# Three-layer cross network on one core: chunk 0's second factor loaded by DMA instead of picked by TensorE, two groups changing kind, and the start reordered

## The chip, the cores and the metric

The kernel runs on one core of one Trainium2 chip. The core has a matrix engine (TensorE, PE in the profile, its weight loads PEld), VectorE (DVE), ScalarE (ACT), GpSimd (POOL), SyncE (SP, which here only issues DMAs) and 16 DMA engines. The metric is device time of one execution in microseconds (us). Three runs of the kernel before gave 449.7 to 450.97 us, median 449.76.

## What is computed

```python
def _cin(x0, conv_params, split_flags):          # x0: (512, 32, 16)
    x = x0
    for (W, b), split in zip(conv_params, split_flags):
        h = x.shape[1]
        z = jnp.einsum('bhd,bmd->bhmd', x, x0).reshape(B, h * x0.shape[1], D)
        xk = jax.nn.relu(jnp.einsum('oc,bcd->bod', W, z) + b[None, :, None])
        if split:
            half = xk.shape[1] // 2
            x, xk = (xk[:, :half], xk[:, half:])
        else:
            x = xk
        results.append(xk)
    return jnp.sum(jnp.concatenate(results, axis=1), axis=2)

pooled = _cin(sparse_embed, [(W1, b1), (W2, b2), (W3, b3)], [True, True, False])
return pooled @ Wo.T + bo
```

All in float32. Each layer forms all products of its rows (32 in layer 1, 64 in layers 2 and 3) with the 32 input fields and contracts them with a weight of 128 output rows.

## The kernel before

**Tiling.** The 512 samples times 16 dimensions are 8192 columns, cut into 16 chunks of 512. A chunk passes through the three layers in successive iterations: iteration i works on layer 1 of chunk i, layer 2 of chunk i - 1 and layer 3 of chunk i - 2. A layer's products are tiles of 128 x 512, in groups of four tiles: layer 1 has one group, layers 2 and 3 four each. Each engine runs through the groups in one order, and a running number q counts them: q = 0 is layer 1 of chunk 0; iteration 1 has q = 1 to 4 (layer 2 of chunk 0) and q = 5 (layer 1 of chunk 1); iteration 2 has q = 6 to 9 (layer 3 of chunk 0), q = 10 (layer 1 of chunk 2) and 11 to 14 (layer 2 of chunk 1).

**A group's path.** DVE multiplies the factor in PSUM (`a_ps`, the layer's rows spread over 128 partitions, or `x_ps`, the fields) by the other factor in SBUF (`b_fac` for layers 2 and 3, `shifted` for layer 1) into `z`. Of a *split* group, some tiles are then rounded by ACT to a high part `zh`, POOL subtracts for the low part `zl` (for one tile in some groups DVE does, through `zx_ps`), and PE multiplies high part by high weights, high part by low weights and low part by high weights: three passes for a tile. The group's remaining tiles are *native*: PE multiplies `z` as plain f32 (two records in the trace for each matmul). Of a group whose number is in `NATIVE`, all four tiles are native, and ACT and POOL have nothing to do for it. `z`, `zh` and `zl` have three slots, so DVE may be three groups ahead.

**Between layers.** `x_to_sbuf` (ACT) takes a layer's first output rows from PSUM to `x_out`. From there the rows reach `a_ps` in two ways: for the first halves of chunk 0 (and, in two column halves, of layer 2's) by a matmul with `rep_sb` (`first_rows`, L906), otherwise by a DMA `a_rep<-x_sb` on SP's queue (`spread`) and an ACT copy (`a_to_psum`, L470). For layers 2 and 3, groups 0 and 1 of a layer use the first half of `a_ps`, 2 and 3 the second; the groups with even number use the first half of `b_fac`, the odd ones the second.

**The start.** SP issues its DMAs in the order of L418 to L440, each waiting for its conditions in that order. Chunk 0's `b_fac` isn't loaded: PE picks its rows out of the fields with eight matmuls (`pick_b`, L919), each into a PSUM bank of its own, and ACT copies each bank to `b_fac` (`b_from_psum`, L533). Because the banks are shared, PE's first layer (`first_layer`) and others wait for `b0_made`. ACT also rounds the weights to their high parts (`round_w`, L540) and POOL subtracts for their low parts (`split_w`, L647). ACT copies a later chunk's fields from `shifted` to `x_ps` in `x_to_psum` (L464).

Each engine has one in-order stream; the order is that in which the code calls.

Of the kernel before, what the change touches and what calls it, by code (L numbers as in the profile page):

```python
# [41 lines left out]
ACT = mybir.ActivationFunctionType  # L42
# [34 lines left out]
NATIVE = (0, 1, 2, 3, 4, 6)  # L77
NATIVE_CUT = 2
BSLOTS = 3
XSLOTS = 2  # L80
NAT1 = GT - SPLIT[1][0]
# [148 lines left out]
def cin_kernel(nc, xt, xb, x0, pick, rep, w1, w2, w3, cols, bo, out):  # L230
    with ExitStack() as ctx:
# [34 lines left out]
        pick_sb = w_raw[3][:, 0:2, :]  # L266
# [20 lines left out]
        def psum(name, shape):  # L287
# [25 lines left out]
        pick_loaded = sem("pick_loaded")  # L313
        rep_loaded = sem("rep_loaded")
        x0_half_ready = sem("x0_half_ready")
        b0_picked = sem("b0_picked")
        b0_made = sem("b0_made")
# [3 lines left out]
        b_half_loaded = {c: (sem(f"b{c}_loaded"), sem(f"b{c}_rest_loaded")) for c in range(1, HALVED)}  # L321
# [14 lines left out]
        pick_banks = ((zx_ps[:, 0, :], zx_ps[:, 1, :], x_ps[:], y_ps[3][:]),  # L336
                      (a_ps[:, 0, :], a_ps[:, 1, :], y_ps[2][:], zx_ps[:, 0, :]))
# [25 lines left out]
        def _(sp):  # L363
# [67 lines left out]
            spread(1, 0, (1,))  # L431
# [28 lines left out]
        def _(act):  # L460
# [68 lines left out]
            def b_from_psum(half):  # L529

                for j in range(GT * half, GT * half + GT):
                    act.wait_ge(b0_picked, j + 1)
                    nc.scalar.activation(b_fac[:, j * CH:(j + 1) * CH], pick_banks[half][j % GT], ACT.Copy  # L533
                                         ).then_inc(b0_made, 1)

# [10 lines left out]
            b_from_psum(0)  # L546
            b_from_psum(1)
# [4 lines left out]
            def body(i):  # L552
                here = {step[0]: (step, k) for k, step in enumerate(steps(i))}
                for pos in positions(i):
# [18 lines left out]
                    if i_is(i, 0):  # L573
                        if pos == 0:
                            first_results()
                            round_w(2, 0)
                            a_to_psum(2, 1, 0)
                            round_w(2, 1)
                        continue
                    if i_is(i, 1):  # L580
                        if pos == 3:
                            round_w(3, 0)
                        if pos == 4:
                            act.wait_ge(b0_made, 2 * GT)
                            x_to_psum(1)
                            round_w(3, 1)
# [52 lines left out]
        def _(pool):  # L639
# [13 lines left out]
            def body(i):  # L653
                for k, (pos, layer, g, q, e) in enumerate(steps(i)):
                    if i_is(i, 1) and pos == 4:
                        split_w(3, 0)
                        split_w(3, 1)
# [3 lines left out]
                    if not isinstance(q, int) or q >= RING:  # L661
# [4 lines left out]
                                            ).then_inc(zl_ready, 1)  # L666

# [3 lines left out]
        def _(dve):  # L671
# [53 lines left out]
            def product(i, step, k, held):  # L725
# [15 lines left out]
                else:  # L741
# [3 lines left out]
                    if layer == 2 and i_is(c, 0):  # L745
                        dve.wait_ge(b0_made, GT * (j + 1))
                    elif layer == 2 and isinstance(c, int) and c < HALVED:
# [127 lines left out]
        def _(pe):  # L875
            def first_layer(weights, tiles):
# [6 lines left out]
                pe.wait_ge(b0_made, GT)  # L883
# [29 lines left out]
            def pick_b(half):  # L913

                for r in range(GT):
                    if half and r == GT - 1:
                        pe.wait_ge(b0_made, 1)
                    rows = slice(Q * r, Q * r + Q)
                    nc.tensor.matmul(pick_banks[half][r], pick_sb[rows, half, :], shifted[rows, XREP * CH:XT * CH],  # L919
                                     start=True, stop=True).then_inc(b0_picked, 1)  # L920
# [150 lines left out]
```

## Time and profile before

| | |
|---|---|
| median of three runs | 449.76 us |
| profiled execution | 449.82 us, of it 448.0 us from first to last instruction |
| PE | 438.9 us busy (98%) |
| DVE | 421.0 us (94%) |
| POOL | 404.6 us (90%) |
| ACT | 330.2 us (74%) |
| chain that ended last | PE 86%, DVE 6%, issue 2%, ACT 2%, POOL 2%, DMA 1% |
| granted clock of PE | 1.00 |

Busy time counts from an instruction's start to its end as the profiler shows them; PE's matmuls overlap each other, so the distance of their starts tells their cost. The chain view follows the last instruction back to what released it and gives each piece its share of the time without overlaps.

### The profile page before, as it was taken

The numbers are of one execution on the slowest core, as the hardware profiler recorded it, in microseconds if no ns is written. First come the engines' busy times: TensorE is split into PE (matmuls) and PEld (weight loads), VectorE is DVE, ScalarE is ACT, GpSimd is POOL, SyncE is SP. The second block draws the span as 40 slices with busy tenths as digits, with TensorE's granted clock in tenths as the row PEclk, the third lists the DMA queues.
The fourth block names the chain that finished last, engine by engine and source line by source line (L and its number), as shares of the span: only waits on it lengthen the run. The fifth ranks groups of instructions, "written<-read, shape, count | busy, mean of one in ns | idle before, by whom it ended". The sixth has DMA issues, their size and how long they took to land.

```text
span 448.0 us, 5968 instructions
## 1 busy us (share of the span) xinstructions
PE 438.9 (98%) x1648; PEld 306.0 (68%) x1648; DVE 421.0 (94%) x405; ACT 330.2 (74%) x433; POOL 404.6 (90%) x148
## 2 busy tenths in 40 slices
PE   7897999999999999999999999999999999999998
PEld 3544677767777677777767777777777777776774
DVE  3759989999999999999999999999999999999997
ACT  4526788869688795968869687886968788685662
POOL 0354999999999999999999999999999999998995
PEclk9999999999999999999999999999999999999999
DMA  8919758576737275583727557273765824331100
GB/s 306 314 30 263 288 165 256 151 227 165 236 91 230 86 206 183 160 238 72 228 99 194 203 158 239 58 220 121 183 214 136 251 47 124 124 57 39 29 20 0
DMA packets 17441, 71.80 MB, mean 160 GB/s; under 512 B 2067, under 2 KB 2323, under 8 KB 13332
## 3 DMA queue, kind: packets, MB, share of 16 engines
q1 hardware_dynamic: 17140, 70.99, 53.8%
q10 hardware_dynamic: 288, 0.66, 0.5%
q8 instruction: 6, 0.10, 0.1%
q14 instruction: 7, 0.06, 0.0%
HBM read 55.38 MB, written 0.00 MB: 124 GB/s over the span
## 4 chain that ended last, share of the span: by engine, by line
PE 86%; DVE 6%; issue 2%; ACT 2%; POOL 2%; DMA 1%; SPq 0%; DVEq 0%; POOLq 0%
PE y_ps L990 22%; PE y_ps L999 16%; PE y_ps L979 15%; PE y_ps L981 15%; PE y_ps L985 8%; PE y_ps L1003 5%; DVE z L713 3%; PE y_ps L957 3%; POOL zl L664 2%; DMA w_raw<-pick_dram 1%; DVE a_rep L698 1%; ACT zh L561 1%; DVE zx_ps L713 1%; DVE zl L812 1%; PE a_ps L906 1%
## 5 line engine op out<-in xcount | busy, mean ns | idle before, releaser
L664 POOL TENSOR_TENSOR zl<-z,zh 128x1024 fp32r<-128x1024 f32 (+1 forms) x138 | 396.1, 2908 | 20.6 <-ACT zh L561 19.7
L713 DVE TENSOR_TENSOR z<-a_ps,b_fac 128x1536 f32<-128x1536 f32 (+3 forms) x135 | 245.3, 1823 | 12.7 <-PE a_ps L906 7.1
L561 ACT ACTIVATE zh<-z 128x1024 fp32r<-128x1024 f32 (+1 forms) x138 | 172.6, 1250 | 92.6 <-DVE z L713 92.2
L999 PE MATMUL y_ps<-zl,w_high 128*128 128x512 f32 x338 | 142.7, 518 | 1.9 <-POOL zl L664 1.9
L979 PE MATMUL y_ps<-zh,w_high 128*128 128x512 f32 x338 | 133.0, 394 | 0.6 <-ACT zh L561 0.6
L981 PE MATMUL y_ps<-zh,w_low 128*128 128x512 f32 x338 | 132.1, 391 | 0.0
L999 PEld LDWEIGHTS y_ps<-zl,w_high 128*128 128x128 f32 x338 | 63.1, 188 | 61.4 <-issue 49.1
L990 PE MATMUL y_ps<-z,w_raw 128*128 128x512 f32 x190 | 96.8, 591 | 0.0
L979 PEld LDWEIGHTS y_ps<-zh,w_high 128*128 128x128 f32 x338 | 63.5, 188 | 15.7 <-issue 1.7
L981 PEld LDWEIGHTS y_ps<-zh,w_low 128*128 128x128 f32 x338 | 63.5, 188 | 14.4 <-issue 0.2
L713 DVE TENSOR_TENSOR zx_ps<-a_ps,b_fac 128x512 f32<-128x512 f32 x89 | 61.3, 689 | 0.0
L812 DVE TENSOR_TENSOR zl<-zx_ps,zh 128x512 fp32r<-128x512 f32 x61 | 41.4, 679 | 0.0
L990 PEld LDWEIGHTS y_ps<-z,w_raw 128*128 128x128 f32 x190 | 35.7, 188 | 7.9
L470 ACT ACTIVATE a_ps<-a_rep 128x512 f32<-128x512 f32 x62 | 36.7, 593 | 2.0 <-DMA a_rep<-x_sb 2.0
L713 DVE TENSOR_TENSOR z<-x_ps,shifted 128x1024 f32<-128x1024 f32 x30 | 35.1, 1212 | 1.5 <-ACT x_ps L464 1.4
L519 ACT ACTIVATE results<-y_ps,cols_sb 64x512 f32<-64x512 f32 (+2 forms) x48 | 32.2, 673 | 5.8 <-PE y_ps L999 5.0
L567 ACT ACTIVATE zh<-zx_ps 128x512 fp32r<-128x512 f32 x61 | 35.7, 585 | 0.4
L990 PE MATMUL y_ps<-z,w_sum 128*128 128x512 f32 x60 | 28.2, 592 | 0.0
L508 ACT ACTIVATE x_sb<-y_ps,cols_sb 64x512 f32<-64x512 f32 x31 | 20.9, 675 | 6.0 <-PE y_ps L1003 3.9
L985 PE MATMUL y_ps<-zh,w_low 128*128 128x512 f32 x61 | 24.0, 394 | 0.0
L1003 PE MATMUL y_ps<-zl,w_high 128*128 128x512 f32 x61 | 23.9, 392 | 0.0
L985 PE MATMUL y_ps<-zh,w_high 128*128 128x512 f32 x61 | 23.9, 392 | 0.0
(75 smaller groups left out, 286.4 us busy)
## 6 DMA issues: line engine op xcount, KB each, us to landing
b_fac<-xb_dram SPq DMA_DIRECT2D x13, 2048.0 KB, 10.4
a_rep<-x_sb SPq DMA_DIRECT2D x62, 256.0 KB, 4.0
shifted<-xt_dram SPq DMA_DIRECT2D x15, 1024.0 KB, 6.9
b_fac<-xb_dram SPq DMA_DIRECT2D x4, 1024.0 KB, 10.4
shifted<-xt_dram SPq DMA_DIRECT2D x15, 256.0 KB, 7.9
shifted<-x_dram SPq DMA_DIRECT2D x2, 512.0 KB, 6.1
w_raw<-w_dram SPq DMA_DIRECT2D x1, 640.0 KB, 6.9
w_raw<-w_dram SPq DMA_DIRECT2D x1, 576.0 KB, 7.1
```

The lines of the kernel that those rows point to most:

```text
L470: nc.scalar.activation(a_ps[:, half, :], a_rep[layer][:, half, :], ACT.Copy).then_inc(a_in_psum[layer][half], 1)
L561: nc.scalar.activation(zh[:, slot, 0:end - native, :], z[:, slot, native:end, :], ACT.Copy).then_inc(zh_ready, 1)
L567: nc.scalar.activation(dve_part("high", pos, slot, end - native), zx_ps[:, ZX_BANK[pos], :], ACT.Copy).then_inc(zxh_ready, 1)
L664: nc.gpsimd.tensor_tensor(zl[:, slot, 0:end - native, :], z[:, slot, native:end, :], zh[:, slot, 0:end - native, :].bitcast(F32), ALU.subtract
L713: return nc.vector.tensor_tensor(dst, factor.unsqueeze(1).to_broadcast(list(dst.shape)), others, ALU.mult)
L812: nc.vector.tensor_tensor(low, zx_ps[:, ZX_BANK[pos], :], high.bitcast(F32), ALU.subtract).then_inc(zxl_ready, 1)
L979: nc.tensor.matmul(y, wh[layer][:, w, :], zh[:, slot, t, :], start=(g == 0 and t == 0), stop=False)
L981: nc.tensor.matmul(y, wl[layer][:, w, :], zh[:, slot, t, :], start=False, stop=False)
L985: mm = nc.tensor.matmul(y, weights[layer][:, x_weights, :], dve_part("high", pos, slot, x_part), start=False, stop=False)
L990: mm = nc.tensor.matmul(y, w_raw[layer][:, (natives + splits).index((g, t)), :], z[:, slot, t, :], start=False, stop=False)
L999: mm = nc.tensor.matmul(y, wh[layer][:, w, :], zl[:, slot, t, :], start=False, stop=end_here)
L1003: mm = nc.tensor.matmul(y, weights, dve_part("low", pos, slot, x_part), start=False, stop=last)
```

## The change

It has five parts.

- `pick_b`, `b_from_psum`, the `pick` input and the semaphores `b0_picked` and `b0_made` go. Chunk 0's `b_fac` is loaded by two DMAs of 1024 KB as for chunks 1 and 2, one before and one after the first part of w2. Five instead of two warm-up matmuls stand at the head of PE's stream.
- On SP, the spread of layer 2's second rows (`spread(1, 0, (1,))`) now stands ahead of the load of chunk 1's fields (`load_x(1)`) and of w3.
- `NATIVE` is (0, 1, 2, 6, 7) instead of (0, 1, 2, 3, 4, 6): groups 3 and 4 (layer 2 of chunk 0) become split, group 7 (layer 3 of chunk 0) becomes native.
- The replicate matmuls `first_rows` stand earlier on PE: that of layer 2's second column half after two of group 1's matmuls instead of ahead of all, that of layer 3 ahead of group 5's native tiles instead of behind them.
- ACT copies chunk 1's fields at position 1 of iteration 1, ahead of the roundings of groups 3 and 4; it rounds w2's second part before the copy of the spread rows; POOL makes w3's low parts after group 5.

```diff
-NATIVE = (0, 1, 2, 3, 4, 6)
+NATIVE = (0, 1, 2, 6, 7)
+WARM = 5
...
             load_x0(XREP, XT, fields_loaded)
-            sp.dma_start(pick_sb, pick).then_inc(pick_loaded, 16)
             load_x0(0, NATIVE_CUT, x0_loaded[0])
             load_x0(NATIVE_CUT, GT, x0_loaded[1])
+            sp.dma_start(cols_sb[:], cols).then_inc(cols_loaded, 16)
+            load_b_half(0, 0)
             sp.dma_start(rep_sb, rep).then_inc(rep_loaded, 16)
-            sp.dma_start(cols_sb[:], cols).then_inc(cols_loaded, 16)
             load_w(2, w2, 0)
+            load_b_half(0, 1)
             load_w(2, w2, 1)
+            spread(1, 0, (1,))
             load_x(1)
-            sp.wait_ge(b0_picked, 2 * GT)
             load_w(3, w3, 0)
             load_w(3, w3, 1)
-            sp.wait_ge(x_ready[1], 1)
-            spread(1, 0, (1,))
             load_x(2)
...
                         if pos == 0:
                             first_results()
                             round_w(2, 0)
+                            round_w(2, 1)
                             a_to_psum(2, 1, 0)
-                            round_w(2, 1)
                         continue
                     if i_is(i, 1):
                         if pos == 3:
                             round_w(3, 0)
+                        if pos == 1:
+                            x_to_psum(1)
                         if pos == 4:
-                            act.wait_ge(b0_made, 2 * GT)
-                            x_to_psum(1)
                             round_w(3, 1)
...
             def body(i):
                 for k, (pos, layer, g, q, e) in enumerate(steps(i)):
-                    if i_is(i, 1) and pos == 4:
-                        split_w(3, 0)
-                        split_w(3, 1)
...
+                if i_is(i, 1):
+                    split_w(3, 0)
+                    split_w(3, 1)
...
             pe.wait_ge(zeros_set, 1)
-            for _ in range(2):
+            for _ in range(WARM):
                 nc.tensor.matmul(y_ps[2][:], pooled3[:, 0:P], pooled3[:], start=True, stop=True)
-            pe.wait_ge(fields_loaded, 16)
-            pe.wait_ge(pick_loaded, 16)
-            pick_b(0)
-            pick_b(1)
...
                         if q == 1:
-                            pe.wait_ge(b0_made, 2 * GT)
-                            pe.wait_ge(z1_half_ready, 2)
-                            first_rows(1, columns[1], (x_ready[1], 1)).then_inc(a_in_psum[2][0], 1)
                             for t in range(GT):
+                                if t == 0:
+                                    pe.wait_ge(z1_half_ready, 2)
+                                if t == NATIVE_CUT:
+                                    first_rows(1, columns[1], (x_ready[1], 1)).then_inc(a_in_psum[2][0], 1)
                                 nc.tensor.matmul(y[:, columns[0]], weights[t], z[:, slot, t, columns[0]],
                                                  start=(t == 0), stop=False)
...
+                    if i_is(i, 1) and layer == 1:
+                        first_rows(2, slice(0, CH), (x_ready[2], 1)).then_inc(a_in_psum[3][0], 1)
                     if layer == 1:
                         pe.wait_ge(z_front_ready, c + natives_before(q))
                     for t in range(native):
                         mm = nc.tensor.matmul(y, w_raw[layer][:, (natives + splits).index((g, t)), :], z[:, slot, t, :],
                                               start=False, stop=False)
                     mm.then_inc(front_used, 1)
-                    if i_is(i, 1) and layer == 1:
-                        first_rows(2, slice(0, CH), (x_ready[2], 1)).then_inc(a_in_psum[3][0], 1)
```

How it moves the instructions, at three places. The lines of the changed kernel have other numbers (its L396 is L401 before, L386 is L391, L371 and L373 are L376 and L378, L403 is L408, L411 is L416, L458 is L464, L464 is L470, L527 is L540, L546 is L561, L888 is L906, L927 is L957, L949 is L979).

On SP, from the third x0 load to the load of w3; before:

```order
L422 DMA pooled<-rep_dram 128x128
L423 DMA cols_sb<-cols_dram 128x8
L408 DMA w_raw<-w_dram 128x1280
L408 DMA w_raw<-w_dram 128x768
L376 DMA shifted<-xt_dram 128x1x2048
L378 DMA shifted<-xt_dram 128x1x512
L408 DMA w_raw<-w_dram 128x1152
L408 DMA w_raw<-w_dram 128x896
L401 DMA a_rep<-x_sb 128x1x512
```

And in the changed kernel:

```order
L416 DMA cols_sb<-cols_dram 128x8
L386 DMA b_fac<-xb_dram 128x1x2048
L418 DMA pooled<-rep_dram 128x128
L403 DMA w_raw<-w_dram 128x1280
L386 DMA b_fac<-xb_dram 128x1x2048
L403 DMA w_raw<-w_dram 128x768
L396 DMA a_rep<-x_sb 128x1x512
L371 DMA shifted<-xt_dram 128x1x2048
L373 DMA shifted<-xt_dram 128x1x512
L403 DMA w_raw<-w_dram 128x1152
L403 DMA w_raw<-w_dram 128x896
```

Chunk 1's fields (the `shifted<-xt_dram` pair) moved from the fifth and sixth place to behind both halves of `b_fac`, all of w2 and the spread.

On ACT, from the outputs of layer 1 of chunk 0 to the rounding of group 5; before:

```order
L495 ACTIVATE results<-y_ps,cols_sb 64x256 x2
L540 ACTIVATE w_high<-w_raw 128x768
L470 ACTIVATE a_ps<-a_rep 128x512
L540 ACTIVATE w_high<-w_raw 128x768
L540 ACTIVATE w_high<-w_raw 128x896
L464 ACTIVATE x_ps<-shifted 128x512
L540 ACTIVATE w_high<-w_raw 128x896
L561 ACTIVATE zh<-z 128x1024
```

In the changed kernel:

```order
L489 ACTIVATE results<-y_ps,cols_sb 64x256 x2
L527 ACTIVATE w_high<-w_raw 128x768 x2
L464 ACTIVATE a_ps<-a_rep 128x512
L458 ACTIVATE x_ps<-shifted 128x512
L546 ACTIVATE zh<-z 128x1024
L552 ACTIVATE zh<-zx_ps 128x512
L527 ACTIVATE w_high<-w_raw 128x896
L546 ACTIVATE zh<-z 128x1536
L527 ACTIVATE w_high<-w_raw 128x896
L546 ACTIVATE zh<-z 128x1024
```

The roundings of groups 3 and 4 are new, and the copy of chunk 1's fields stands ahead of both.

On PE, group 5 (layer 1 of chunk 1) and the groups behind it; before, up to the high parts of group 7:

```order
L981 MATMUL y_ps<-zh,w_low 128x512
L990 MATMUL y_ps<-z,w_sum 128x512 x2
L906 MATMUL a_ps<-x_sb,pooled 128x512
L999 MATMUL y_ps<-zl,w_high 128x512 x2
L1003 MATMUL y_ps<-zl,wq 128x512
L957 MATMUL y_ps<-z,w_raw 128x512 x4
L979 MATMUL y_ps<-zh,w_high 128x512
```

In the changed kernel, up to the high parts of group 8:

```order
L951 MATMUL y_ps<-zh,w_low 128x512
L888 MATMUL a_ps<-x_sb,pooled 128x512
L962 MATMUL y_ps<-z,w_sum 128x512 x2
L969 MATMUL y_ps<-zl,w_high 128x512 x2
L973 MATMUL y_ps<-zl,wq 128x512
L927 MATMUL y_ps<-z,w_raw 128x512 x8
L949 MATMUL y_ps<-zh,w_high 128x512
```

The replicate matmul into `a_ps` stands ahead of the two native tiles, and groups 6 and 7 are eight native tiles in a row.

## Rows read from the trace of the kernel before

**Rows 1.** The page: busy us (share) and instructions; granted clock in 40 slices.
```profile
PE 438.9 (98%) x1648; PEld 306.0 (68%) x1648; DVE 421.0 (94%) x405; ACT 330.2 (74%) x433; POOL 404.6 (90%) x148
...
PEclk9999999999999999999999999999999999999999
```

**Rows 2.** Stretch: its length, busy PE, PEld, DVE, ACT, POOL, clock, DMA share, GB/s.
```profile
75.00:100.00 25.00, 25.00 (x98) 17.91 (x96) 25.00 (x25) 19.42 (x28) 24.69 (x10) 1.00 0.68 207
```

**Rows 3.** Chain that ended last, steady part: start us, length us, what.
```profile
92.88 1.72 PE y_ps L990 x4
...
119.28 1.72 PE y_ps L990 x4
```

**Rows 4.** Chain that ended last, first 60 us.
```profile
8.23 0.91 PE zx_ps L919 x2
...
18.40 12.03 PE y_ps L957 x32
...
39.83 3.50 POOL zl L664
...
44.56 0.23 PE y_ps L979
...
50.48 0.23 PE y_ps L979
```

**Rows 5.** PE's instructions: start, length, what, idle before and its releaser.
```profile
1.35 3.78 PE L924 MATMUL y_ps<-pooled 128*128 128x512 f32 x4 [1.35 <-POOL pooled L641]
...
43.37 0.96 PE L999 MATMUL y_ps<-zl,w_high 128*128 128x512 f32 x3 [1.45 <-POOL zl L664]
```

**Rows 6.** DVE's instructions in order, first 45 us.
```profile
7.43 0.69 DVE L713 TENSOR_TENSOR z<-shifted 128x512 f32<-128x512 f32 x1 [7.43 <-DMA shifted<-x_dram]
...
16.51 8.15 DVE L713 TENSOR_TENSOR z<-a_ps,b_fac 128x512 f32<-128x512 f32 x8 [1.45 <-PE a_ps L906]
...
34.15 4.02 DVE L713 TENSOR_TENSOR z<-a_ps,b_fac 128x1024 f32<-128x1024 f32 x3 [4.53 <-PE a_ps L906]
```

**Rows 7.** Single DMAs, by issue: w2 end, chunk 1's fields, w3 end, spread, chunk 2's.
```profile
w_raw<-w_dram SPq DMA_DIRECT2D x1, 384.0 KB, 7.4
...
shifted<-xt_dram SPq DMA_DIRECT2D x1, 256.0 KB, 9.3
...
w_raw<-w_dram SPq DMA_DIRECT2D x1, 448.0 KB, 7.8
...
a_rep<-x_sb SPq DMA_DIRECT2D x1, 256.0 KB, 3.6
...
shifted<-xt_dram SPq DMA_DIRECT2D x1, 256.0 KB, 7.9
```

In Rows 7 the columns are what is moved, the queue, the count, the size and the us from issue to landing.

**Rows 8.** SP's issues in order of time: start us, us, what.
```profile
3.75 0.91 SPq L408 DMA_DIRECT2D w_raw<-w_dram  x2
...
5.45 0.58 SPq L378 DMA_DIRECT2D shifted<-xt_dram  x1
9.16 0.82 SPq L408 DMA_DIRECT2D w_raw<-w_dram  x2
15.75 0.60 SPq L401 DMA_DIRECT2D a_rep<-x_sb  x1
...
17.05 1.20 SPq L378 DMA_DIRECT2D shifted<-xt_dram  x1
```

**Rows 9.** ACT's instructions in order, 21 to 23 us.
```profile
21.47 0.58 ACT L464 ACTIVATE x_ps<-shifted 128x512 f32<-128x512 f32 x1
21.99 0.93 ACT L540 ACTIVATE w_high<-w_raw 128x896 fp32r<-128x896 f32 x1
```

**Rows 10.** POOL's instructions in order, 20 to 31 us.
```profile
20.80 5.92 POOL L647 TENSOR_TENSOR w_low<-w_raw,w_high 128x768 fp32r<-128x768 f32 x3 [1.51 <-ACT w_high L540]
27.87 2.35 POOL L664 TENSOR_TENSOR zl<-z,zh 128x1024 fp32r<-128x1024 f32 x1 [1.15 <-ACT zh L561]
```

**Rows 11.** Chunk 1's first b half, issued behind a spread: KB, us from issue to landing.
```profile
b_fac<-xb_dram SPq DMA_DIRECT2D x1, 1024.0 KB, 7.8
```

More of the change, by code:

```diff
@@ L227, in iterate, with cin_kernel @@
         body(i)
-def cin_kernel(nc, xt, xb, x0, pick, rep, w1, w2, w3, cols, bo, out):
+def cin_kernel(nc, xt, xb, x0, rep, w1, w2, w3, cols, bo, out):
     with ExitStack() as ctx:
@@ L264, in cin_kernel @@
         z_fifth = results3
-        pick_sb = w_raw[3][:, 0:2, :]
         pooled12 = sb("pooled12", [P, BATCH + SAMPLES])
@@ L320, in cin_kernel @@
         z1_half_ready = sem("z1_half_ready")
-        b_half_loaded = {c: (sem(f"b{c}_loaded"), sem(f"b{c}_rest_loaded")) for c in range(1, HALVED)}
+        b_half_loaded = {c: (sem(f"b{c}_loaded"), sem(f"b{c}_rest_loaded")) for c in range(HALVED)}
         b_loaded = sem("b_loaded")
@@ L527, in y_to_sbuf @@
                 results_to_sbuf(layer, c)
[L529 to L534, printed above, removed]
             def round_w(layer, part):
@@ L744, in product @@
                                    ].rearrange("p (j n) -> p j n", j=GT)
-                    if layer == 2 and i_is(c, 0):
-                        dve.wait_ge(b0_made, GT * (j + 1))
-                    elif layer == 2 and isinstance(c, int) and c < HALVED:
+                    if layer == 2 and isinstance(c, int) and c < HALVED:
                         dve.wait_ge(b_half_loaded[c][j], 16)
@@ L882, in first_layer @@
                                      start=(t == 0), stop=False)
-                pe.wait_ge(b0_made, GT)
                 for t in range(NATIVE_CUT):
@@ L911, in dot @@
                                         part[rows, first:first + SAMPLES], start=start, stop=stop)
[L913 to L920, printed above, removed]
             pe.wait_ge(zeros_set, 1)
-            for _ in range(2):
+            for _ in range(WARM):
                 nc.tensor.matmul(y_ps[2][:], pooled3[:, 0:P], pooled3[:], start=True, stop=True)
-            pe.wait_ge(fields_loaded, 16)
-            pe.wait_ge(pick_loaded, 16)
-            pick_b(0)
-            pick_b(1)
             def body(i):
@@ L952, in body @@
                         n = columns[1] if q == 1 else slice(0, CH)
-                        pe.wait_ge(z_front_ready, q + 1)
+                        pe.wait_ge(z_front_ready, natives_before(q) + max(i - 1, 0) + 1)
                         for t in range(GT):
@@ L965, in body @@
                         pe.wait_ge(wq_made, 1)
-                    if layer == 2 and i_is(i, 2) and g == 0:
+                    if layer == 2 and i_is(i, 1) and g == 2:
                         pe.wait_ge(w_split[2], 2)
-                    if layer == 3 and i_is(i, 2) and g == 1:
+                    if layer == 3 and i_is(i, 2) and g == 2:
                         pe.wait_ge(w_split[3], 2)
@@ L1050 @@
     shifts = [4 * block + t + 1 + row for t in range(4)] + [row + 0 * block]
-    from_row, to = np.arange(P)[:, None, None] % Q, np.arange(P)[None, None, :]
-    pick = from_row == 4 * (4 * np.arange(2)[None, :, None] + to % 4)
     rep = np.arange(Q)[:, None] == np.arange(P)[None, :] // 4
@@ L1057 @@
         "x0": np.stack([x[0, s.ravel() % Q] for s in shifts], axis=1).reshape(P, -1),
-        "pick": pick.astype(x.dtype), "rep": np.tile(rep.astype(x.dtype), (4, 1)),
+        "rep": np.tile(rep.astype(x.dtype), (4, 1)),
         "w1": np.concatenate([w1a[:, :NAT1], w1b[:, :NAT1], w1a[:, NAT1:], w1b[:, NAT1:], w1q], axis=1),
```

8 lines of the change are left out of this document (removed).

## Prediction

> **What bounds the kernel now.** I first read the engine shares and the granted clock. TensorE (PE) is busy 98% of 448.0 us, and its clock is granted at 9 or more tenths in all forty slices, the 2.4 GHz level [rows 1]. Shares alone don't prove a bound, since VectorE (DVE) and GpSimd (POOL) also stand at 94% and 90%. So next comes a stretch of the steady part: from 75 to 100 us PE and DVE are busy 25.00 of 25.00 us and POOL 24.69 [rows 2]. The third view settles it, the chain of work that ended last. Between 92.88 and 119.28 us, one chunk, it is made of PE pieces alone, and a chunk costs 26.4 us of matmul passes [rows 3]. So the kernel is a solid block of PE work with an irregular start, and the change leaves the block alone. Whatever it brings is how much earlier, or later, the block starts. My marker is PE's first high-part matmul of group 10 (layer 1, chunk 2), the first behind all that is changed: 50.48 us [rows 4].
>
> **The ledger of PE work ahead of the marker.** A native tile is one f32 matmul, two records; the 12.03 us piece [rows 4] is 32 records, 8 of them half as wide, so 14 tiles of 0.86 us. One high or low pass is 0.23 us [rows 4], a split tile three of them, 0.69. Groups 3 and 4 become one native and three split tiles each: 2.93 instead of 3.44 us, twice, saves 1.0. Group 7 goes from four split tiles (2.76) to four native ones (3.44) and costs 0.7. Net -0.3 us. The rest must come out of PE's idle time before 50 us, so I follow each wait.
>
> **Part 1, no picks (groups 0 to 2).** The picks held PE until 9.13 us (8.23 + 0.91) [rows 4]. Five warm-up matmuls, ten records, take their place. Four records took 3.78 us [rows 5]; ten at that pace would last 9.5 us, but the last pick's 0.91 us [rows 4] shows PE at full pace there, so I count the other six at 0.43 us: done at 7.7. DVE's first product waited for x until 7.43 us [rows 6]; the pick's DMA ahead of it was one issue of some 0.4 us, so it starts at about 7.05, and PE's first matmul behind the 0.69 us product and the weight sum at about 8.2. That is 0.9 us earlier. The replicate matmul of the second column half now has two of group 1's matmuls (0.86 us) ahead of it, in time that PE had idled, of which I count 0.7. Group 1 then ends at 18.5 us instead of 20.1 (18.40 + 1.72) and group 2 at 21.95 instead of 23.6. This needs chunk 0's b in time. The queue moved 2304 KB (chunk 1's x, w3) between the landing of w2's second part, about 4.2 + 7.4 = 11.6 us, and that of w3's, 9.6 + 7.8 = 17.4 [rows 7, 8]: 2.5 us per 1024 KB. By that the first b half is due at 11.2 us, and DVE wants it at 12.9; the second at 15.4, wanted at 17.3. Cover of 1.7 and 1.9 us.
>
> **Part 2, groups 3 and 4 split.** w2's second part lands behind two b halves less the pick (1920 KB), 11.6 + 4.8 = 16.4 us. The spread of layer 2's second rows landed at 15.75 + 3.6 = 19.35, 2.0 us behind w3 [rows 7, 8]; now at 18.4. DVE is through with group 2 at 19.65 (two products of 1.2 us, from the eight in 8.15 us [rows 6]) and with group 3 at 21.3. Now **the step that decides**: ScalarE (ACT) has to copy chunk 1's fields to PSUM (L464) *before* it rounds group 3. That copy ran at 21.47 us [rows 9] without a wait, because the fields, issued at 5.45, had landed at 14.75 [rows 7, 8]. They are now behind both b halves, w2 and the spread. How long do they take? The nearest row is chunk 2's fields: issued at 17.05 us, behind a spread as here, they landed at 24.95, 5.6 us behind that spread [rows 7, 8]. I take this one, since the same kind of transfer stands ahead: 18.4 + 5.6 = **24.0 us**. The other bound is chunk 1's own load, 3.15 us behind what was ahead of it (14.75 - 11.6): 21.6 us.
>
> With 24.0: the copy (0.58) ends at 24.6 and group 3's rounding at 25.7 (1.06, scaled from the 0.93 for 896 columns [rows 9]). **PE idles from 21.95 to 25.8**, a new wait of 3.85 us. Group 3 takes 1.38 (six passes) + 0.86 + 0.69 us, which just hides POOL's 2.35 [rows 10], and ends at 28.9. On ACT the 0.93 us of w3's first part stands before group 4's rounding (1.5), done at 28.5; POOL's three-tile subtraction (3.50 [rows 4]) ends at 32.1, and three last passes at 32.85. Layer 2 of chunk 0 is complete 2.4 us *later* than before (18.40 + 12.03 = 30.43).
>
> **Part 3, the replicate matmul ahead of group 5's native tiles.** Before, DVE sat 4.53 us until 34.15 for it [rows 6], 3.7 us behind layer 2's end. The native tiles (1.72 [rows 3]) go from between: DVE starts group 6 at 34.9, 2.0 us behind. Group 5 ends on PE at 37.2.
>
> **Part 4, group 7 native.** Before, the chain ran through DVE, ACT and POOL's 3.50 us there, PE waited 1.45 us at its end [rows 5], and group 7 ended at 44.56 [rows 4]. Native, PE has 37.2 + 3.45 + 3.45 = 44.1: the stall goes for 0.7 us of extra passes. w3's low parts, two of some 2.0 us (5.92 for three [rows 10]), now follow POOL's group 5, 34.4 to 38.6 us, and are wanted at 44.1: no cost. Their cover would be gone if POOL reached them after 40. Group 8 ends at 47.05. Late next is group 9's subtraction: DVE and ACT are no earlier than before, POOL ends it at 49.0, PE at 50.1. **The marker moves from 50.48 to about 50.1, -0.4 us.** DVE then is 0.4 us late where PE is 0.4 early; the three slots of z are deep enough for that, and I charge nothing.
>
> The profiled execution took 449.82 us (448.0 of span, 1.8 around it), 0.06 above the median of 449.76. 449.82 - 0.4 = 449.4.
>
> **Rivals.**
> *A, the fields land promptly.* With 21.6 us, ACT has rounded group 3 at 23.2, layer 2 ends at 30.5 as before, DVE starts group 6 at 32.5 instead of 34.15, and the marker falls to 47.5: 3.0 us gained, 446.8. In between, a microsecond of landing is one of time. For it: chunk 1's own row. Against it: the row behind a spread.
> *B, b's halves are slow (the other side).* Chunk 1's first half, issued about 0.6 us behind a spread, took 7.8 us [rows 11]; with the spread's 3.6 taken off and the issue added that is 4.8 us, 2.3 over my price, for each half. All that is behind in the queue, the fields too, lands 2.3 to 4.6 us later, and every microsecond beyond the first 0.4 is a loss against before: 451.7 to 454.0. It can be told from no change from 1.75 us of delay on. Against it: with many DMAs queued the same engines kept 2.5 us per 1024 KB.
> *C, PE falls to half pace in the new wait.* Coming out of idleness PE needed 3.78 us for four records [rows 5], the pace of the 1.2 GHz level, against 0.43 each later. The longest later wait that I can show, 1.45 us, left the clock granted in full; no row has one of 3.85. If group 3 starts at that pace, its six passes and native tile take 2.24 us more: 451.6.
> The Trainium skill ("TensorE: Matmul & The Clock Gate", Part 1: The HAM clock gate) has the array go back to half clock when it idles long enough; the trace's start agrees, its later waits are too short to tell.
> *D, the stream can't run ahead*, because POOL has only 0.3 us of slack in 25 [rows 2]. A head start of 3 us would be lost; of mine hardly any is there to lose. 449.8, inside the forecast.
>
> **How the numbers follow.** Forecast, fields at 23 to 25.7 us, D with it: 0.44. A and what lies between: 0.36. B 0.13, C 0.07. A measurement here can tell about 0.3%, 1.35 us. So faster 0.36, same 0.44, slower 0.20. The range goes from just beyond A, 446.3, to the near ends of B and C, 451.8. The forecast alone: 448.1 to 451.1.
>
> **What would show it.** In the profile after: ACT's copy of chunk 1's fields waiting for its DMA until about 24 us; PE idle before group 3 for 3 to 4 us; DVE's group 6 product at about 34.9; no PE wait between groups 5 and 8; the marker at about 50.1. I am wrong if that copy starts before 23 us (faster), if b's halves land over a microsecond after 12.9 and 17.3 (slower), or if group 3's passes come 0.43 instead of 0.23 us apart.

## The result: 0.9 us slower, and the profile after

The changed kernel takes 450.64 us (median of 12 runs, 450.18 to 451.32); the kernel before took 449.75 in 12 runs beside it. One run of the kernel before (638.68 us) and one of e6 below (1153.9 us) were disturbed, far outside all others, and are left out. The ratio is 1.002, with a 95% interval of 1.0011 to 1.0029. I had forecast 449.4, so 0.4 us gained where 0.9 were lost. The loss lies inside the 0.3% that I took as the limit of a measurement, and inside the range, but it has the other sign and twelve runs tell it apart.

The profiled execution took 451.2 us, 0.56 above the median, with a span of 449.4. The page's engine line and its clock line, which answer to [rows 1]:

```profile
PE 440.6 (98%) x1640; PEld 307.6 (68%) x1640; DVE 420.7 (94%) x404; ACT 327.4 (73%) x426; POOL 406.8 (91%) x149
...
PEclk9989999999999999999999999999999999999999
```

The shares tell nothing about the difference. The clock line does: in the third slice, 22 to 34 us, PE was not granted its full clock.

The marker. The chain that ended last in the changed kernel, its pieces from 16 to 53 us (start us, length us, what):

```profile
16.48 8.49 DMA shifted<-xt_dram
...
24.99 0.60 ACT x_ps L458
25.59 0.98 ACT zh L546
...
26.71 0.47 PE y_ps L949
...
27.91 0.85 PE y_ps L955 x2
28.76 1.71 PE y_ps L962 x2
30.47 0.82 PE y_ps L969 x2
...
33.77 0.69 PE y_ps L969 x3
...
35.38 1.05 PE a_ps L888 x2
...
39.05 6.87 PE y_ps L927 x16
...
51.79 0.23 PE y_ps L949
...
52.71 1.72 PE y_ps L962 x4
```

Before, the chain's early part ran over the picks and PE [rows 4]. Now it comes out of the DMA of chunk 1's fields: issued at 16.48 us, landed at 24.97, then ACT's copy, ACT's rounding of group 3, and only then PE. Group 10 starts at 51.79 us instead of 50.48. From there on a chunk is the same PE work, and the 1.3 us are the 1.4 by which the span grew.

PE's waits of half a microsecond and more behind the warm-up (PE's instructions in order; start, length, what, idle before and its releaser), to be held beside [rows 5]:

```profile
1.35 7.46 PE L897 MATMUL y_ps<-pooled 128*128 128x512 f32 x10 [1.35 <-POOL pooled L626]
...
12.49 0.67 PE L888 MATMUL a_ps<-x_sb,pooled 32*128 32x256 f32 x2 [0.65 <-ACT x_sb L486]
...
26.71 0.47 PE L949 MATMUL y_ps<-zh,w_high 128*128 128x512 f32 x1 [4.01 <-ACT zh L546]
```

Before there were waits of 0.51, 0.64 and 1.45 us between 35 and 44 us. They are gone, and one of 4.01 us stands in their place. What follows it is seen in the stretches (length, busy PE, PEld, DVE, ACT, POOL, granted clock, DMA share, GB/s):

```profile
27.00:28.00 1.00, 1.00 (x5) 0.84 (x4) 0.69 (x1) 1.00 (x3) 1.00 (x1) 0.86 0.86 356
28.00:29.00 1.00, 1.00 (x3) 0.70 (x3) 0.95 (x2) 1.00 (x2) 1.00 (x1) 0.50 1.03 418
29.00:30.00 1.00, 1.00 (x3) 0.34 (x1) 1.00 (x2) 1.00 (x2) 0.56 (x2) 0.50 0.88 342
30.00:31.00 1.00, 1.00 (x3) 0.64 (x2) 1.00 (x1) 1.00 (x2) 1.00 (x1) 0.50 0.12 43
31.00:32.00 1.00, 1.00 (x5) 0.77 (x5) 0.09 (x1) 1.00 (x3) 1.00 (x1) 0.93 0.00 0
```

PE idled 4.01 us, worked one more microsecond at its full pace, and was then granted 0.50, the 1.2 GHz level, for over three microseconds: two passes of L955 take 0.85 us in the chain instead of 0.46, and the native tile (L962) 1.71 instead of 0.86.

### The profile page after: what moved, and what is told of

Read it like the earlier page. It is cut to its first block, busy times and chain, and to the rows that moved or that the text cites. A ratio compares the mean times of both kernels' runs of the same rounds, so it can differ in the third digit from the quotient of the medians.

```text
span 449.4 us, 5933 instructions
## 1 busy us (share of the span) xinstructions
PE 440.6 (98%) x1640; PEld 307.6 (68%) x1640; DVE 420.7 (94%) x404; ACT 327.4 (73%) x426; POOL 406.8 (91%) x149
## 4 chain that ended last, share of the span: by engine, by line
PE 87%; DVE 5%; issue 2%; ACT 2%; DMA 2%; POOL 1%; SPq 0%; DVEq 0%; POOLq 0%
PE y_ps L962 22%; PE y_ps L969 16%; PE y_ps L949 16%; PE y_ps L951 16%; PE y_ps L955 8%; PE y_ps L973 5%; DVE z L699 2%; DMA shifted<-xt_dram 2%; PE y_ps L897 2%; PE y_ps L927 2%; DVE a_rep L684 1%; ACT zh L546 1%; POOL zl L646 1%; DVE zx_ps L699 1%; DVE zl L796 1%
## 5 line engine op out<-in xcount | busy, mean ns | idle before, releaser
L646 POOL TENSOR_TENSOR zl<-z,zh 128x1536 fp32r<-128x1536 f32 (+1 forms) x139 | 398.4, 2903 | 21.7 <-ACT zh L546 21.4
L546 ACT ACTIVATE zh<-z 128x1536 fp32r<-128x1536 f32 (+1 forms) x139 | 173.7, 1250 | 88.0 <-DVE z L699 87.6
L969 PE MATMUL y_ps<-zl,w_high 128*128 128x512 f32 x340 | 144.4, 520 | 0.5 <-POOL zl L646 0.5
L949 PE MATMUL y_ps<-zh,w_high 128*128 128x512 f32 x340 | 133.9, 394 | 4.0 <-ACT zh L546 4.0
L969 PEld LDWEIGHTS y_ps<-zl,w_high 128*128 128x128 f32 x340 | 63.7, 189 | 61.1 <-issue 48.8
L962 PE MATMUL y_ps<-z,w_raw 128*128 128x512 f32 x194 | 99.8, 595 | 0.0
L949 PEld LDWEIGHTS y_ps<-zh,w_high 128*128 128x128 f32 x340 | 63.8, 188 | 19.2 <-issue 5.0
L962 PEld LDWEIGHTS y_ps<-z,w_raw 128*128 128x128 f32 x194 | 36.7, 189 | 8.2
L464 ACT ACTIVATE a_ps<-a_rep 128x512 f32<-128x512 f32 x62 | 36.6, 591 | 1.2 <-DMA a_rep<-x_sb 1.2
L962 PE MATMUL y_ps<-z,w_sum 128*128 128x512 f32 x60 | 28.3, 594 | 0.0
L955 PE MATMUL y_ps<-zh,w_low 128*128 128x512 f32 x62 | 24.6, 398 | 0.0
L955 PE MATMUL y_ps<-zh,w_high 128*128 128x512 f32 x62 | 24.5, 395 | 0.0
L973 PE MATMUL y_ps<-zl,w_high 128*128 128x512 f32 x62 | 24.3, 393 | 0.0
```

The lines of the kernel that those rows point to most:

```text
L464: nc.scalar.activation(a_ps[:, half, :], a_rep[layer][:, half, :], ACT.Copy).then_inc(a_in_psum[layer][half], 1)
L546: nc.scalar.activation(zh[:, slot, 0:end - native, :], z[:, slot, native:end, :], ACT.Copy).then_inc(zh_ready, 1)
L646: nc.gpsimd.tensor_tensor(zl[:, slot, 0:end - native, :], z[:, slot, native:end, :], zh[:, slot, 0:end - native, :].bitcast(F32), ALU.subtract
L949: nc.tensor.matmul(y, wh[layer][:, w, :], zh[:, slot, t, :], start=(g == 0 and t == 0), stop=False)
L955: mm = nc.tensor.matmul(y, weights[layer][:, x_weights, :], dve_part("high", pos, slot, x_part), start=False, stop=False)
L962: mm = nc.tensor.matmul(y, w_raw[layer][:, (natives + splits).index((g, t)), :], z[:, slot, t, :], start=False, stop=False)
```

## The experiments

Each kernel differs from the changed one as its diff shows; lines left out of a diff are marked by three dots. All medians are set beside its 450.64, and the theory under test is called *fields*: the late landing of chunk 1's fields holds ACT, and ACT holds PE. The runs came in three batches, e1 to e4, e5 to e8 and e9 to e11, and beside each the kernel before was run again: 449.77, 449.73 and 450.4 us.

### e1: the copy of the fields behind group 4's rounding

```diff
                         if pos == 3:
                             round_w(3, 0)
-                        if pos == 1:
-                            x_to_psum(1)
                         if pos == 4:
+                            x_to_psum(1)
                             round_w(3, 1)
```

> The changed kernel with one ACT instruction moved: the copy of chunk 1's fields to PSUM behind the rounding of group 4 instead of ahead of that of group 3. Theory 'fields' (the late landing of the fields, at 24.97 us, holds ACT and so PE): group 3's rounding starts at about 21.7 instead of 25.5 us, but the rounding of w3's first part, whose DMA landed at 26.4 us, now holds group 4 until 27.3, so a second wait of PE of about 3 us shows there; layer 2 of chunk 0 ends on PE at about 33.1 instead of 34.5 and the time falls by 1.3 us to about 449.3. Rival 'split groups' (POOL's subtractions of groups 3 and 4 are what makes layer 2 late, whenever they start): no change, 450.6, PE idle behind group 4's matmuls for POOL. Rival 'clock' (only the half-pace stretch costs): both waits of PE are shorter than before, so the clock stays and the time falls by 0.7 only, to 449.9.

449.92 us, 0.7 less, where I had expected 1.3. On its face that is what the rival *clock* foretold, but not its picture. ACT's instructions and PE's second wait:

```profile
21.58 1.06 ACT L546 ACTIVATE zh<-z 128x1024 fp32r<-128x1024 f32 x1 [2.37 <-DVE z L698]
...
26.04 0.95 ACT L527 ACTIVATE w_high<-w_raw 128x896 fp32r<-128x896 f32 x1 [2.78 <-DMA w_raw<-w_dram]
```

```profile
28.41 0.80 PE L948 MATMUL y_ps<-zh,w_high 128*128 128x512 f32 x1 [2.23 <-ACT zh L546]
```

Group 3 is rounded at 21.58 instead of 25.53, so the copy was what held it. Then ACT waits again, for w3, as the theory had it, and layer 2 ends at 33.1 us (34.46 in the changed kernel), which was the forecast. The two profiled executions are 1.3 us apart (449.88 and 451.2) and the medians only 0.7: that of the changed kernel lies 0.56 above its median. The rival's premise, that the clock stays behind these waits, is refuted: it fell behind the 2.23 us too (stretch, columns as above).

```profile
29.00:30.00 1.00, 1.00 (x4) 0.81 (x3) 1.00 (x1) 0.72 (x1) 1.00 (x1) 0.50 0.52 197
```

### e2: PE kept busy in the wait

```diff
                     if layer == 2 and i_is(i, 1) and g == 2:
+                        pe.wait_ge(results_ready[1], 1)
+                        for _ in range(4):
+                            nc.tensor.matmul(y_ps[3][:], pooled3[:, 0:P], pooled3[:], start=True, stop=True)
                         pe.wait_ge(w_split[2], 2)
```

> The changed kernel with four more f32 matmuls on zeros into a free PSUM bank just ahead of group 3, so PE is busy to about 26.1 us in the wait that it has anyway; nothing else moves. Theory 'fields': PE still starts group 3 at 26.7; the granted clock stays at 1.00 from 27 to 31 us, group 3 ends at about 29.9 instead of 31.5, but group 4's subtraction on POOL (29.5 to 33.0) then bounds, so layer 2 ends at 33.8 instead of 34.5 and the time falls by 0.7 us to about 449.9. Rival 'clock': the half pace is the whole loss against my forecast, the time falls by 1.7 us to 448.9. If the clock falls all the same (the extra work counts as none), nothing changes: 450.6.

450.33 us, 0.3 less, where I had expected 0.7; the ranges of single runs overlap, so this difference is small beside its noise. The profile is clear. The clock stayed (stretches, as above), and POOL became the bound behind it (PE's instructions):

```profile
28.00:30.00 2.00, 2.00 (x8) 1.03 (x7) 1.94 (x3) 2.00 (x3) 1.57 (x2) 1.00 0.88 354
```

```profile
26.93 0.47 PE L952 MATMUL y_ps<-zh,w_high 128*128 128x512 f32 x1 [0.66 <-ACT zh L546]
33.31 0.97 PE L972 MATMUL y_ps<-zl,w_high 128*128 128x512 f32 x3 [0.72 <-POOL zl L646]
```

Layer 2 ends at 34.28 (33.31 + 0.97) instead of 34.46, with fields that landed 0.2 us later than in the changed kernel's profile. Counted from the start of ACT's copy, it ends 9.47 us behind in the changed kernel (24.99 to 34.46) and 9.07 here (25.21 to 34.28). In the profiles of e6 and e7, where PE also slowed, it is 9.2 and 9.3. So the half pace costs 0.2 to 0.4 us on the path, and not the 1.6 us by which three of the chain's pieces were longer (0.39 for L955, 0.85 for L962, 0.36 for L969): POOL's subtraction of group 4 would have held PE anyway.

### e3: the fields ahead of the spread

```diff
             load_w(2, w2, 1)
-            spread(1, 0, (1,))
             load_x(1)
+            spread(1, 0, (1,))
             load_w(3, w3, 0)
```

> The changed kernel with two lines on SP swapped: the load of chunk 1's fields stands ahead of the spread of layer 2's second rows, so it isn't behind a spread. Theory 'fields': they land about 3.2 us behind w2, at 19 to 20 us; the spread lands later, at about 21 us instead of 18.8, so DVE starts group 3 at about 21.9 instead of 19.9 and ACT rounds it at about 23.6; w3's landing at about 26 us then holds the rounding of group 4. Layer 2 ends at about 33.1 instead of 34.5, time about 449.3. Rival 'the fields are slow in themselves' (not because of the spread ahead): they land at 22 us or later, and the gain is below 0.7 us. Rival 'clock': the wait of PE falls to about 2 us, the clock stays, the gain is 0.7 us.

448.29 us, 2.35 less, and 0.5% faster than before (0.9937 to 0.9968). SP's issue of the fields, and the DMA view of w2's second part and of that issue (KB, us from issue to landing):

```profile
6.53 0.60 SPq L373 DMA_DIRECT2D shifted<-xt_dram  x1
```

```profile
w_raw<-w_dram SPq DMA_DIRECT2D x1, 384.0 KB, 11.1
shifted<-xt_dram SPq DMA_DIRECT2D x1, 256.0 KB, 13.0
```

They landed at 19.5 us, 3.1 us behind w2 (5.28 + 11.1 = 16.4), the price of 3.15 us that I had worked out for rival A and had not taken. Behind the spread, which landed at 18.78 us (15.18 + 3.6), the same 1280 KB needed 6.2 us.

The swap changes more than the place in the queue. The spread waits for rows that ACT hands over at about 15.2 us, and SP issues in order, so behind it the fields were issued at 16.48; ahead of it they are issued at 6.53. In the changed kernel the DMA engines had run short of work by then, as the stretches show (columns as above):

```profile
15.00:16.00 1.00, 1.00 (x5) 0.64 (x4) 0.00 (x0) 0.97 (x3) 0.00 (x0) 1.00 0.37 148
16.00:17.00 1.00, 1.00 (x5) 0.62 (x5) 0.54 (x1) 0.98 (x3) 0.04 (x1) 1.00 0.51 66
```

In e3 the same two stretches moved 481 and 418 GB/s. And w3, issued from 17.72 us on, moved beside the fields: at the 311 GB/s that the trace has for the 6.19 us from the spread's landing to the fields', I estimate 1.9 MB, 0.6 more than the fields' own 1280 KB (1.3 MB). In e3 it was 408 GB/s for 3.1 us, the fields alone. So 3.1 and 6.2 us are not two prices of one transfer.

The gain is larger than I expected of the swap, 1.35 us, because w3 was there in time too. PE's waits shrank to these:

```profile
23.90 0.47 PE L949 MATMUL y_ps<-zh,w_high 128*128 128x512 f32 x1 [1.54 <-ACT zh L546]
30.67 0.97 PE L969 MATMUL y_ps<-zl,w_high 128*128 128x512 f32 x3 [1.08 <-POOL zl L646]
```

Behind 1.54 us of waiting the clock did not fall.

### e4: the groups' kinds of before

```diff
-NATIVE = (0, 1, 2, 6, 7)
+NATIVE = (0, 1, 2, 3, 4, 6)
...
-                    if layer == 2 and i_is(i, 1) and g == 2:
+                    if layer == 2 and i_is(i, 2) and g == 0:
                         pe.wait_ge(w_split[2], 2)
-                    if layer == 3 and i_is(i, 2) and g == 2:
+                    if layer == 3 and i_is(i, 2) and g == 1:
                         pe.wait_ge(w_split[3], 2)
```

> The changed kernel with the groups' kinds of before: NATIVE is (0, 1, 2, 3, 4, 6) again, and PE's waits for w2's and w3's low parts stand where they stood. What is left is the load of b by DMA, the order on SP, and the earlier replicate matmuls. Theory 'fields': PE runs from group 2 through group 4 without a wait, layer 2 ends at about 29.6 us (34.5 in the changed kernel, 30.4 before); the fields' landing then costs nothing on PE's path, but ACT (w3 landing at 26.4 and 27.6 us) hands over layer 2's rows at 31.5; the marker comes at about 48.8 us, time about 448.1. Rival 'b by DMA costs': layer 2 ends no earlier than 30.4 and the time is 449.7 or more.

447.92 us, 2.7 less than the changed kernel and 0.5% less than before (0.9931 to 0.9961). So all the rest of the change (the b load, the queue order, the earlier replicate matmuls and the order on ACT) is a gain of 1.8 us together, and the new kinds turn it into a loss. The fields are as late as ever, and nobody on PE's path waits for them; only the 0.58 us for ACT's `x_sb` goes back to a DMA, w3's landing at 27.4 us (ACT, then PE):

```profile
24.84 0.60 ACT L458 ACTIVATE x_ps<-shifted 128x512 f32<-128x512 f32 x1 [5.43 <-DMA shifted<-xt_dram]
```

```profile
31.21 1.09 PE L888 MATMUL a_ps<-x_sb,pooled 32*128 32x512 f32 x2 [0.58 <-ACT x_sb L502]
41.57 0.97 PE L969 MATMUL y_ps<-zl,w_high 128*128 128x512 f32 x3 [1.38 <-POOL zl L646]
```

### e5: no DMA on ACT before groups 3 and 4

```diff
-                        if pos == 3:
-                            round_w(3, 0)
-                        if pos == 1:
-                            x_to_psum(1)
                         if pos == 4:
+                            x_to_psum(1)
+                            round_w(3, 0)
                             round_w(3, 1)
```

> The changed kernel with both things that hold ACT for a DMA moved behind group 4's rounding: the copy of chunk 1's fields and the rounding of w3's first part. Moving the copy alone left a wait of PE of 2.2 us at group 4, because w3 landed at 26.0, and the clock fell there. Theory 'DMA landings hold ACT': now no DMA stands before groups 3 and 4, group 4 is rounded at about 26.0, PE waits for POOL only (about 1 to 1.5 us), the clock stays at 1.00, layer 2 ends at about 30.3 instead of 34.5 and the time is about 447.1. Rival 'split groups' (POOL on the path is worth as much as the DMA): layer 2 ends no earlier than 32 and the time is 448.5 or more.

447.05 us, 3.6 less, and 0.7% faster than before (0.9898 to 0.9955). This is the change as it stands, split groups and all, with two ACT instructions behind another. PE's waits:

```profile
22.48 0.47 PE L947 MATMUL y_ps<-zh,w_high 128*128 128x512 f32 x1 [0.21 <-ACT zh L546]
...
29.25 0.97 PE L967 MATMUL y_ps<-zl,w_high 128*128 128x512 f32 x3 [1.08 <-POOL zl L644]
```

Layer 2 ends at 30.2 instead of 34.46. The rival, that splitting groups 3 and 4 is itself what costs, falls: all but the 1.08 us for POOL was ACT's order.

### e6 and e7: the other two parts undone

e6 puts layer 3's replicate matmul back behind group 5's native tiles; e7 makes group 7 split again.

```diff
-                    if i_is(i, 1) and layer == 1:
-                        first_rows(2, slice(0, CH), (x_ready[2], 1)).then_inc(a_in_psum[3][0], 1)
...
                     mm.then_inc(front_used, 1)
+                    if i_is(i, 1) and layer == 1:
+                        first_rows(2, slice(0, CH), (x_ready[2], 1)).then_inc(a_in_psum[3][0], 1)
```

> The changed kernel with the replicate matmul of layer 3's rows back behind group 5's native tiles, as before. Theory 'part 3 gives back 1.7 us': DVE starts group 6 at about 38.2 instead of 36.5, and since groups 6 and 7 on PE want it by 39.1, PE waits 0.3 us there and later 1 to 1.5 us for group 8's or 9's rounding and subtraction; time about 451.9 (between 451.3 and 452.4). Rival 'native group 7 already covers DVE's lateness': the time is that of the changed kernel within 0.3 us, 450.3 to 450.9.

452.5 us, 1.9 more, where I had expected 1.3 (at most 452.4 us). DVE and PE:

```profile
37.15 6.28 DVE L699 TENSOR_TENSOR z<-a_ps,b_fac 128x1024 f32<-128x1024 f32 x5 [4.88 <-PE a_ps L888]
```

```profile
38.52 7.10 PE L927 MATMUL y_ps<-z,w_raw 128*128 128x512 f32 x16 [0.51 <-DVE z L699]
...
51.26 0.97 PE L969 MATMUL y_ps<-zl,w_high 128*128 128x512 f32 x3 [0.84 <-POOL zl L646]
```

DVE starts group 6 at 37.15, 3.7 us behind the end of layer 2 (32.73 + 0.69 = 33.4 in its chain), as before the change; in the changed kernel it is 36.47, 2.0 behind 34.46. The 1.7 us of part 3 are as forecast, and they do reach the end. (This profile took 451.83 us, 0.7 under the median.)

```diff
-NATIVE = (0, 1, 2, 6, 7)
+NATIVE = (0, 1, 2, 6)
...
-                    if layer == 3 and i_is(i, 2) and g == 2:
+                    if layer == 3 and i_is(i, 2) and g == 1:
```

> The changed kernel with group 7 split again. Theory 'part 4' (a stall of about 2 us is exchanged for 0.7 us of passes): PE waits about 0.5 us for ACT and 1.4 for POOL at group 7, as before, and the time is about 1.2 us more, 451.8. Rival 'part 3 alone was enough' (DVE starts group 6 1.7 us earlier relative to layer 2's end, so the split group 7 would be ready): PE doesn't wait there, and 0.7 us of saved passes gives 449.9.

451.54 us, 0.9 more (1.2 expected), with the old wait back at group 7:

```profile
45.09 0.96 PE L969 MATMUL y_ps<-zl,w_high 128*128 128x512 f32 x3 [1.36 <-POOL zl L646]
```

### e8: all groups of chunk 0 native but two, w3 rounded late

```diff
-NATIVE = (0, 1, 2, 6, 7)
+NATIVE = (0, 1, 2, 3, 4, 6, 7)
...
-                        if pos == 3:
-                            round_w(3, 0)
                         if pos == 1:
                             x_to_psum(1)
-                        if pos == 4:
-                            round_w(3, 1)
                         if pos == 0:
                             x_to_sbuf(2, 0)
+                            round_w(3, 0)
+                            round_w(3, 1)
...
-                    if layer == 2 and i_is(i, 1) and g == 2:
+                    if layer == 2 and i_is(i, 2) and g == 0:
```

> The changed kernel with groups 3, 4, 6 and 7 all native and the rounding of w3 behind the handing over of layer 2's rows to layer 3. Undoing the kinds alone gave 447.92, with ACT's x_sb at 30.4 instead of 29.7 (held by w3's landing at 27.4) and 1.38 us of waiting for POOL at group 7. Theory 'waits decide, not passes': the 1.7 us of extra passes against the changed kernel are more than paid, layer 3's rows are in PSUM at about 31.5, PE has no wait over 0.5 us from group 0 to group 10, time about 446.2 (445.6 to 446.9). Rival 'passes decide' (ledger of PE work): it is no faster than 447.9 plus the 0.7 us of group 7.

446.22 us, the fastest of all: 1.0% under the kernel before (0.987 to 0.9934) and 4.4 us under the changed one. From 14.55 us to the steady part its chain consists of PE pieces alone:

```profile
14.55 1.10 PE y_ps L918 x4
15.66 0.62 PE a_ps L886 x2
16.28 1.06 PE y_ps L918 x4
17.34 12.08 PE y_ps L925 x32
...
30.36 1.05 PE a_ps L886 x2
31.41 1.92 PE y_ps L960 x4
...
34.02 6.87 PE y_ps L925 x16
...
47.68 1.72 PE y_ps L960 x4
```

It has 1.0 us more of passes ahead of group 10 than the changed kernel (groups 3 and 4 native; the 1.7 in my expectation was a miscount) and reaches that group's native tiles 5.0 us earlier (47.68 against 52.71). PE's passes were not what made this start long.

### e9: a larger dose

```diff
             spread(1, 0, (1,))
-            load_x(1)
             load_w(3, w3, 0)
             load_w(3, w3, 1)
+            load_x(1)
```

> The changed kernel with the load of chunk 1's fields behind both parts of w3 on SP, a larger dose of the suspected cause. 1024 KB more stand ahead of it, 2.5 us at the price that held so far. Theory 'fields': they land at about 27.3 instead of 24.97 us, ACT's copy waits for them, PE waits about 6.3 instead of 4.0 us ahead of group 3, and the time rises by as much, to about 453.0 (452.3 to 453.6). Rival 'something else in the queue order' (w3 earlier helps ACT as much): less than 1 us more.

453.46 us; the kernel before ran at 450.4 in this third batch, so 3.1 us above it where the changed kernel was 0.9. The fields landed at 26.45, not 27.3 (ACT), and PE waited 5.56 us:

```profile
26.45 0.60 ACT L458 ACTIVATE x_ps<-shifted 128x512 f32<-128x512 f32 x1 [7.11 <-DMA shifted<-xt_dram]
```

```profile
28.17 0.77 PE L949 MATMUL y_ps<-zh,w_high 128*128 128x512 f32 x1 [5.56 <-ACT zh L546]
```

The 1.5 us, where I had counted 2.5 for w3, fit with w3 having moved beside the fields in the other order already. 1.5 us of later landing gave 1.5 us of later start. Group 4's first pass is 2.5 us later (33.85 against 31.36): PE was at half pace from group 3's very first pass here, and from its fifth in the changed kernel, and that is the other microsecond. The direction and the place are as the theory says; the landing was mis-sized by 0.85 us.

### e10 and e11: four and two warm-up matmuls

```diff
-WARM = 5
+WARM = 4
```

(e11 has 2; both are edits of e8.)

> The kernel with groups 0 to 4, 6 and 7 native and w3's rounding late (446.22), with four instead of five warm-up matmuls. In the profiles so far the ten warm-up records took 5.99 to 7.61 us, and where they took over 6.7, they held PE's first layer past 8.05 us, when its operands were there. Theory 'warm-up overhangs': eight records end by 8.1 us even at 0.85 us each, the first layer is never held, and the median falls by 0.2 to 0.4 us, to about 445.95, with less spread. Rival 'the fifth is needed to have the clock up': PE is at half pace in part of the first layer, the time is 446.2 or more.

446.27 us: no change against e8's 446.22, and the spread of single runs is no smaller. The 0.2 to 0.4 us that I expected were not seen; as the kernel before ran 0.7 us higher in this batch than in e8's, so small a gain could hide. In this profile the fifth matmul was not needed: eight records ended 1.14 us ahead of the first layer, whose first four records took 1.13 us, as in e8 (1.14).

> As the kernel with groups 0 to 4, 6 and 7 native and w3's rounding late (446.22), with two warm-up matmuls, the number of the kernel before. They end at 5.1 us and PE is idle until 8.05, 2.9 us. Theory 'idle time lowers the clock' (it fell behind waits of 2.23 us and more, not behind 1.54): the first layer runs at half pace for 3 us or more, its records come 0.43 instead of 0.215 us apart, and the time rises by 1.5 to 2, to about 447.9. Rival 'warm-up isn't needed': PE is at full pace as it was for the picks, which came 1.1 us behind the same two matmuls, and the time falls to 445.9.

448.07 us, 1.8 more than e10 in the same batch. PE's instructions:

```profile
7.94 2.08 PE L863 MATMUL y_ps<-z,w_sum 128*128 128x256 f32 x4 [2.81 <-DVE w_sum L751]
9.81 1.91 PE L866 MATMUL y_ps<-z,w_sum 128*128 128x256 f32 x4
```

Four half-width records come in 1.87 us (9.81 - 7.94), where the changed kernel needs 0.87 (9.52 - 8.65). By the replicate matmul e11 is 1.77 us behind e10 (14.34 against 12.57), which is the whole difference. Without the picks something must keep PE busy ahead of the first layer, and two matmuls don't.

## Why the prediction was wrong, point by point

**The bound and the marker: right.** The block behind group 10 kept its length; the marker moved by 1.3 us and the span by 1.4.

**Part 1: right but for the warm-up.** The b halves landed at 10.9 and 15.1 us (2.77 + 8.1 and 4.61 + 10.5) where I had 11.2 and 15.4, and rival B is out: nothing waited for them. The ten warm-up records ended at 8.8 us instead of 7.7 and held the first layer to 8.65. Group 2 ended at 22.70 (17.32 + 5.38), forecast 21.95. That had no direct price, as PE then waited anyway, but the spread was issued at 15.18 where my numbers gave 14.8 (18.4 - 3.6), and with it the fields 0.4 us later.

**Part 2: the step that failed is "18.4 + 5.6 = 24.0 us" with the sum built on it.** The mechanism is as I told it, down to which ACT instruction stands before which; two sizes were off. First, the fields landed at 24.97: issued at 16.48 instead of 16.1, and under way for 8.5 us instead of 7.9. The row from which I took the 5.6 us had nothing issued behind it until 31.18 us, while here w3 stands right behind and moved beside it; that it came within 1 us is partly luck. In the profiles of e2, e4, e6, e7 and e8, with the same queue order, ACT's copy starts between 24.2 and 25.3 us, so my 24.0 lies just below the earliest of them.

Second, I gave the half clock behind the wait a chance of 0.07 as a rival of its own, while it was a consequence of the forecast case. I had written that no row showed what 3.85 us of idling does, and then put nothing for it into the sum. e2 prices it at 0.3 us in the median and 0.4 on the path. Layer 2 ended at 34.46 where I had 32.85: 1.0 for the landing, 0.4 for the half pace, and 0.2 that e2 also has, in the last three passes (0.97 us behind the wait for POOL, 0.75 in my sum). With these terms the sum is -0.4 + 1.0 + 0.4 + 0.2 = +1.2 us, and the marker moved by 1.3. The medians are only 0.9 apart; the sum stands for the profiled execution, and no trace shows which term is smaller in the others.

**Rival C: its mechanism came, its price did not.** I had 2.24 us, the whole slowing of group 3. The profile shows such a slowing (the clock at 0.50 from 28 to 31 us; the sign that I had named, passes 0.43 us apart, holds from group 3's fifth pass on), but most of it lay beside POOL's 3.5 us for group 4. The Trainium skill ("TensorE: Matmul & The Clock Gate", Part 1: The HAM clock gate) says that PE falls back to half clock behind idle time; the runs here agree: it fell behind waits of 2.23, 3.5 to 4.0 and 5.56 us, and not behind those of 0.66 and 1.54.

**Rival A did not come.** Its 21.6 us took the price of a queue that is kept full. e3 makes that so and has the fields at 19.5. e5, in which they hold nobody, is A's case for the rest of the sum: layer 2 ended at 30.2 us (A had 30.5) and the time was 447.05 (A had 446.8).

**Part 3: right.** DVE started group 6 2.0 us behind layer 2's end, as forecast (at 36.47 and not 34.9, as that end was late); e6 shows 3.7 without it and 1.9 us of time.

**Part 4: right.** No wait of PE between groups 5 and 8, and e7 loses 0.9 us without it, where stall less passes had given 1.4.

**Rival D: refuted for the sizes tried.** e8 enters the stream 3.7 us ahead of the kernel before, whose chain has for the same native tiles

```profile
51.41 1.72 PE y_ps L990 x4
```

against 47.68 in e8, and its median is 3.5 us lower: POOL's small slack did not take the head start back.

What stays open: how the 6.2 us of the fields behind the spread divide between the engines' shortage of work, w3 moving beside them, and the spread's own transfer. The trace shows the first two; no run issues the fields late without a spread, or holds w3 back.

## What to carry to other kernels

When a group is changed so that an engine which had nothing to do there now has (ACT rounding groups 3 and 4), read everything that stands *ahead* of the new instruction on that engine, and for each wait on a DMA take the landing from the new place in the queue. A DMA wait that was free in the old order is the first thing to move behind the new work: e5 is this change with two ACT calls moved, and it gains 2.7 us where the change lost 0.9. Where a DMA is put behind one that must wait for data on the same issuing engine, it can't be issued before that data is there, and the queue may run dry meanwhile: the fields' issue went from 5.45 us to 16.48. And where a sum contains a new idle time of a few microseconds on TensorE, the half pace behind it belongs in that sum, less whatever other engine bounds the same stretch.

## What the runs showed that I had not expected

The clock was still full in the first microsecond behind the 4.01 us wait and fell only then. Behind 3.54 us (e6), 3.84 us (e7) and 5.56 us (e9) PE was at half pace from the first pass. So the length of the wait alone doesn't tell from which pass on PE is slow.

At the very start the granted clock that the profile shows does not tell PE's pace. In e11 the stretch from 8 to 10 us is shown at 1.00 (PE 2.00 of 2.00 us busy, five matmul records), although its records come at half pace; the distance of the records has to be read instead.

```profile
8.00:10.00 2.00, 2.00 (x5) 1.63 (x6) 2.00 (x4) 0.01 (x1) 0.00 (x0) 1.00 0.95 392
```

The same ten warm-up records took between 5.99 us (e1) and 7.61 us (e2) in different profiles, by when PE came up to full pace in them: its weight loads come 0.43 us apart from 4.6 us on in e1 and only from 7.9 us on in e2.
